# A graph and state-space stage: the row-selecting one-hot turned by TensorE, one of four gathered tiles weighted by ScalarE

### What does this kernel compute?

```python
# graph attention: one score per edge and head, summed by target node
e = leaky_relu(s_src[src] + s_tgt[tgt], 0.2)
exp_e = exp(e - max(e))
denom = segment_sum(exp_e, tgt, num_segments=n)
attn = exp_e / (denom[tgt] + 1e-16)
agg = segment_sum(proj[src] * attn[:, :, None], tgt, num_segments=n)
...
# Mamba: 16 states, a scan over the nodes in order of degree
def step(h, t):
    dA_t, dBx_t, C_t = t
    h = dA_t * h + dBx_t
    return (h, h @ C_t)
```

### What was edited?

`sel` is no longer compared on VectorE. TensorE multiplies each 128 x 128 block of `selT` with a bf16 identity, which turns it, into `work_ps`, and ScalarE copies the bank into `sel`. Of the four gathered tiles of a quad VectorE weights three, and ScalarE the fourth, one instruction for each head. GpSimd's subtraction that fed the comparison goes, and VectorE's first `gather_up` moves ahead of `read_out`. Where a step also uses `work_ps` for the next chunk (steps 1 to 11), TensorE waits for ScalarE's copy first.

```diff
+BY_DVE = QUAD - 1
...
 # GpSimd, chunk
-                        pool.wait_ge(sel_ok, START + quad_no(g, s - RING) + 1)
...
-                    nc.gpsimd.tensor_tensor(rel[:, q].rearrange("p (b m) -> p b m", b=PAIRS),
-                                            idx[:, q, :, 1].rearrange("p (b m) -> p b m", b=PAIRS),
-                                            slot_base[...].unsqueeze(2).to_broadcast([P, PAIRS, PAIR]),
-                                            ALU.subtract).then_inc(rel_ok, 1)
...
 # TensorE
+            def turn_one_hot(g, s, bank_read):
+                if not there(g, s):
+                    return
+                if bank_read is not None:
+                    pe.wait_ge(*bank_read)
+                pe.wait_ge(selT_ok, START + quad_no(g, s) + 1)
+                pe.wait_ge(sel_ok, START + quad_no(g, s))
+                for m in range(QUAD):
+                    last = nc.tensor.matmul(work_ps[:, m * P:(m + 1) * P], selT[:, s % 2, m * P:(m + 1) * P], ident_h[:], start=True, stop=True)
+                last.then_inc(turn_mm, 1)
...
             def sum_rows(g, s):
                 pe.wait_ge(weighed, START + quad_no(g, s) + 1)
+                pe.wait_ge(weighed_act, START + quad_no(g, s) + 1)
...
             def chunk(g, c, first, final):
                     target_scores(g, s + 2) if s + 2 < STATES else target_scores(g + 1, s + 2 - STATES)
+                    turn_one_hot(*after(g, s + 2), bank_read_before(g, s, first, final))
+                    if 1 <= s <= 11 and there(*after(g, s + 2)):
+                        pe.wait_ge(sel_ok, START + quad_no(g, s) + 3)
...
 # ScalarE
             def one_hot_waits(g, s):
                         act.wait_ge(st_mm, START + quad_no(g, s - 2) + 1)
+                        act.wait_ge(turn_mm, START + quad_no(g, s - 2) + 1)
...
+            def bring(g, s):
+                act.wait_ge(turn_mm, START + quad_no(g, s) + 1)
+                if there(g, s - 2):
+                    act.wait_ge(acc_mm[PAIRS - 1], START + quad_no(g, s - 2) + 1)
+                nc.scalar.activation(sel[:, s % 2].rearrange("p m n -> p (m n)"), work_ps[:], ACT.Copy).then_inc(sel_ok, 1)
...
+            def weigh_last(g, s):
+                act.wait_ge(exp_ok, START + quad_no(g, s) + 1)
+                for h in range(HEADS):
+                    feats = got[:, q, BY_DVE, h * FO:(h + 1) * FO]
+                    last = nc.scalar.activation(feats, feats, ACT.Identity, scale=got[:, q, BY_DVE, D + h:D + h + 1])
+                last.then_inc(weighed_act, 1)
...
             def chunk(g, c, first, final):
                     exponential(*after(g, s + 1))
+                    weigh_last(*after(g, s + 1))
                     save(g, s)
+                    bring(*after(g, s + 2))
...
 # VectorE
-            def select(g, s):
-                dve.wait_ge(rel_ok, START + quad_no(g, s) + 1)
-                if there(g, s - 2):
-                    dve.wait_ge(acc_mm[PAIRS - 1], START + quad_no(g, s - 2) + 1)
-                nc.vector.tensor_tensor(sel[:, s % 2], count[:].unsqueeze(1).to_broadcast([P, QUAD, P]),
-                                        rel[:, q].unsqueeze(2).to_broadcast([P, QUAD, P]), ALU.is_equal).then_inc(sel_ok, 1)
...
             def weigh(g, s):
-                feats = got[:, q, :, 0:D].rearrange("p m (h f) -> p m h f", h=HEADS)
+                feats = got[:, q, 0:BY_DVE, 0:D].rearrange("p m (h f) -> p m h f", h=HEADS)
...
             def chunk(g, c, first, final):
+                    gather_up(g, s, 0)
                     read_out(g, s)
-                    gather_up(g, s, 0)
-                    select(*ahead)
                     gather_up(g, s, 1)
```

More of the change, by code:

```diff
@@ L551, in stage_both @@
         token = sb(nc, ctx, "g_token", [P, 2])
-        count = sb(nc, ctx, "g_count", [P, P])
+        ident_h = sb(nc, ctx, "g_ident_h", [P, P], BF16)
         ones = sb(nc, ctx, "g_ones", [P, P])
@@ L564, in stage_both @@
         slot_tile = sb(nc, ctx, "g_slot_tile", [1, PAIRS_ALL], I32)
-        slot_base = sb(nc, ctx, "g_slot_base", [P, PAIRS_ALL], I32)
         slot_minus = sb(nc, ctx, "g_slot_minus", [P, PAIRS_ALL])
@@ L578, in stage_both @@
         idx = sb(nc, ctx, "g_idx", [P, RING, QUAD, 2], I32)
-        rel = sb(nc, ctx, "g_rel", [P, RING, QUAD], I32)
         got = sb(nc, ctx, "g_got", [P, RING, QUAD, ROW])
@@ L618, in stage_both @@
         target_in = sems(nc, ctx, "g", "target_in0 target_in1")
-        rel_ok, sel_ok, away_ok, selT_ok, st_mm, gz_ok, lr_ok, logit_ok, emax_ok, exp_ok, weighed = sems(
-            nc, ctx, "g", "rel_ok sel_ok away_ok selT_ok st_mm gz_ok lr_ok logit_ok emax_ok exp_ok weighed")
+        sel_ok, away_ok, selT_ok, turn_mm, st_mm, gz_ok, lr_ok, logit_ok, emax_ok, exp_ok, weighed, weighed_act = sems(
+            nc, ctx, "g", "sel_ok away_ok selT_ok turn_mm st_mm gz_ok lr_ok logit_ok emax_ok exp_ok weighed weighed_act")
         acc_mm, acc_ok = (sems(nc, ctx, "g", f"{n}0 {n}1") for n in ("acc_mm", "acc_ok"))
@@ L667, in chunk @@
                         sp.sem_inc(passed, 1)
-                        sp.wait_ge(rel_ok, START + quad_no(g, s - RING) + 1)
-                        sp.sem_inc(passed, 1)
                     for b in range(PAIRS):
@@ L705, in _ @@
             nc.gpsimd.iota(minus_p[:], [[0, 1]], base=0, channel_multiplier=-1, allow_small_or_imprecise_dtypes=True).then_inc(consts, 1)
-            nc.gpsimd.iota(count[:], [[1, P]], base=0, channel_multiplier=0, allow_small_or_imprecise_dtypes=True).then_inc(consts, 1)
             nc.gpsimd.memset(state[:], 0.0).then_inc(state0, 1)
@@ L721, in _, with split_low @@
             nc.gpsimd.memset(scratch[:, 0:USED], 0.0).then_inc(zeroed, 1)
-            def split_low(g, c, rels, uses):
+            def split_low(g, c, settles, uses):
                 mid, low = slice(BC, 2 * BC), slice(2 * BC, 3 * BC)
@@ L729, in split_low @@
                 pool.sem_inc(passed_pool, 1)
-                pool.wait_ge(rel_ok, START + rels)
+                pool.wait_ge(settled, START + settles)
                 nc.gpsimd.tensor_tensor(rest[low], dbc[low], parts[c][low], ALU.subtract).then_inc(rest_ok, 1)
@@ L743, in chunk @@
                     if first and s == RING:
-                        split_low(0, 0, RING, [1] * RING)
+                        split_low(0, 0, RING + 1, [1] * RING)
                     if there(g, s - RING):
                         pool.wait_ge(acc_mm[PAIRS - 1], START + quad_no(g, s - RING) + 1)
-                        pool.wait_ge(sel_ok, START + quad_no(g, s - RING) + 1)
                     pool.wait_ge(idx_in[q], START + 16 * PAIRS * (n + 1))
@@ L753, in chunk @@
                             in_offset=bass.IndirectOffsetOnAxis(ap=idx[:, q, m, 0:1], axis=0)).then_inc(got_in[q], 16)
-                    nc.gpsimd.tensor_tensor(rel[:, q].rearrange("p (b m) -> p b m", b=PAIRS),
-                                            idx[:, q, :, 1].rearrange("p (b m) -> p b m", b=PAIRS),
-                                            slot_base[:, bass.ds(quad_no(g, s) * PAIRS, PAIRS)].unsqueeze(2).to_broadcast([P, PAIRS, PAIR]),
-                                            ALU.subtract).then_inc(rel_ok, 1)
                     if s == STATES - 2 and not final:
-                        split_low(g + 1, 1 - c, quad_no(g, s) + 1, [n + 1, n + 1, n + 1, n])
+                        split_low(g + 1, 1 - c, quad_no(g, s) + 2, [n + 1, n + 1, n + 1, n])
             chunks(pool, chunk)
@@ L765, in _ @@
             pe.wait_ge(below_in, START + 32)
-            pe.wait_ge(consts, START + 8)
+            pe.wait_ge(consts, START + 7)
             pe.wait_ge(dve_set, START + 2)
@@ L865, in target_scores, with bank_read_before @@
                 last.then_inc(st_mm, 1)
+            def turn_one_hot(g, s, bank_read):
[8 more added lines that the diff above has]
+                last.then_inc(turn_mm, 1)
+            def bank_read_before(g, s, first, final):
+                if s == 0 or s > 12:
+                    return None
+                if s in (2, 3):
+                    return None if first else (yrow_ok, START + 2 * (g - 1) + s - 1)
+                if final or s == 1:
+                    return None
+                sem, n = {4: (xs_ok, 1), 5: (xs_ok, 2), 6: (xz_ok, 1), 7: (xz_ok, 2), 8: (z_ok, 1), 9: (z_ok, 2),
+                          10: (dbc_ok, 2), 11: (nabs_ok, 1), 12: (nabs_ok, 2)}[s]
+                return sem, START + 2 * (g + 1) + n
             def sum_rows(g, s):
@@ L876, in sum_rows, with after @@
                     last.then_inc(acc_mm[b], 1)
+            def after(g, s):
+                return (g, s) if s < STATES else (g + 1, s - STATES)
             def chunk(g, c, first, final):
@@ L914, in _ @@
             pe.wait_ge(pick_ok, START + 1)
-            pe.wait_ge(skip_ok, START + 2)
+            pe.wait_ge(skip_ok, START + 3)
             pe.wait_ge(dve_set, START + TABLES + 8)
@@ L918, in _ @@
             target_scores(0, 0)
```

(31 more changed lines are left out.)

### What does the profiler show before the change?

How to read it: one execution, slowest core, us unless ns; L and a number is a source line. 1 busy time by engine, 2 the same in 40 slices (tenths; PEclk the granted TensorE clock), 3 DMA queues, 4 the chain that set the end, 5 groups by cost and what they waited for, 6 DMA issues and landing times. The chain is left out here.

```text
span 4559.4 us, 74620 instructions
## 1 busy us (share of the span) xinstructions
PE 3407.7 (75%) x16696; PEld 2278.2 (50%) x16697; DVE 3123.6 (69%) x6068; ACT 1763.4 (39%) x3204; POOL 1849.9 (41%) x2243
## 2 busy tenths in 40 slices
PE   7886305777777777777777188888888459999998
PEld 5665303444444444444444155555555336666666
DVE  5665916999999999999999456676666323333333
ACT  3232804555555555555554023222222113333333
POOL 0000045766666666666665224343343212222222
PEclk8888557888998888888998589889899779999999
DMA  2122133444444444444457502112121162222221
GB/s 72 52 65 90 50 88 86 113 107 107 111 115 104 111 106 114 110 106 108 112 108 99 142 25 65 54 44 65 37 61 45 52 198 33 33 32 34 34 32 28
DMA packets 383489, 358.51 MB, mean 79 GB/s; under 512 B 169267, under 2 KB 342965, under 8 KB 382948
## 3 DMA queue, kind: packets, MB, share of 16 engines
q1 hardware_dynamic: 297524, 178.07, 15.8%
q0 software_dynamic: 68944, 161.55, 15.3%
q10 hardware_dynamic: 16704, 15.45, 1.3%
HBM read 281.34 MB, written 73.61 MB: 78 GB/s over the span
## 5 line engine op out<-in xcount | busy, mean ns | idle before, releaser
L751 POOL DMA_INDIRECT g_got<-t_table,g_idx x896 | 995.8, 1111 | 291.7 <-issue 272.3
L874 PE MATMUL g_acc_ps<-g_got,g_sel 128*128 128x260 f32 x1792 | 557.7, 465 | 434.7 <-DVE g_got L1290 245.7
L874 PEld LDWEIGHTS g_acc_ps<-g_got,g_sel 128*128 128x128 f32 x1792 | 388.9, 227 | 578.1 <-issue 513.0
L1223 DVE TENSOR_TENSOR_SCAN m_h<-m_decay,m_state,m_drive 128x448 f32<-128x448 f32 x448 | 511.5, 1150 | 7.1 <-issue 1.2
L2317 PE MATMUL e_h_ps<-e_w,e_xT 128*128 x848 | 401.8, 597 | 29.8 <-SPq L2267 29.8
L838 PE MATMUL m_y_ps<-m_hc,m_ident 128*128 128x448 f32 x896 | 411.8, 585 | 0.9 <-DVE m_hc L1231 0.9
L2340 PE MATMUL e_y_ps<-e_w,e_hT 128*128 x1696 | 383.8, 379 | 0.8 <-DVE e_y L2458 0.8
L1001 ACT ACTIVATE m_decay<-m_dt,m_a_neg 128x448 f32<-128x448 f32 x448 | 273.6, 659 | 156.3 <-DVE m_dt L1202 76.6
L2340 PEld LDWEIGHTS e_y_ps<-e_w,e_hT 128*128 128x128 f32 x1696 | 314.2, 190 | 39.5 <-issue 1.4
L1290 DVE TENSOR_TENSOR g_got<-g_got 128x1024 f32<-128x1024 f32 x224 | 273.6, 1221 | 28.6 <-issue 25.0
L199 POOL DMA_INDIRECT t_xs<-r_xrows,r_rank_i x49 | 47.7, 974 | 599.8 <-DVE r_rank_i L489 585.2
(11 more groups left out here) (418 smaller groups left out, 6893.7 us busy)
## 6 DMA issues: line engine op xcount, KB each, us to landing
g_target<-in_targets SPq DMA_DIRECT2D x448, 128.0 KB
e_w<-in_ffn_W SPq DMA_DIRECT2D x16, 1024.0 KB, 9.7
g_got<-t_table,g_idx POOLq DMA_INDIRECT x896
e_rows<-t_xd ACTq DMA_DIRECT2D x106, 130.0 KB, 2.1
g_idx<-in_edges SPq DMA_DIRECT2D x448, 2.0 KB
t_table<-p_tab SPq DMA_DIRECT2D x14, 462.0 KB, 4.5
p_x<-in_xT SPq DMA_DIRECT2D x14, 448.0 KB, 5.1
t_xnT<-p_xn SPq DMA_DIRECT2D x14, 448.0 KB, 2.7
```

What stands on the lines that cost most here:

```text
L751: nc.gpsimd.indirect_dma_start(out=got[:, q, m, :], out_offset=None, in_=t["table"], in_offset=bass.IndirectOffsetOnAxis(ap=idx[:, q, m, 0 ...
L874: last = nc.tensor.matmul(acc_ps[:, b, 0:D + HEADS], sel[:, s % 2, b * PAIR + m, :], got[:, q, b * PAIR + m, 0:D + HEADS], start=(m == 0), ...
L1223: nc.vector.tensor_tensor_scan(h_t[:, k, :], decay[s % 2][:, k, :], drive[:, k, :], state[:, k, s:s + 1], ALU.mult, ALU.add).then_inc(scan ...
```

### How long did it take before?

| | |
|---|---|
| median of three runs | 4565.53 us (4561.91 to 4566.19) |
| the profiled execution | 4561.1 us |
| its span in the trace | 4559.4 us |
| PE / DVE / ACT / POOL busy over the span | 3407.7 / 3123.6 / 1763.4 / 1849.9 us |
| mean granted TensorE clock | 0.867 of full speed |

### What happened to the run time?

New time over old: 0.9701, so faster.

| | before | after |
|---|---|---|
| median of four runs | 4563.72 us (4552.71 to 4566.19) | 4424.46 us (4418.75 to 4433.93) |
| ratio after / before | | 0.9701 (95%: 0.9676 to 0.9727) |
| the profiled execution | 4561.1 us | 4433.9 us |
| its span in the trace | 4559.4 us | 4431.5 us |
| mean granted TensorE clock | 0.867 | 0.887 |

A forecast was written before the change was run, and what follows sets the result against it. The prediction took VectorE as the limit, busy 765.7 of 800 us. Of 205 us gained from its shorter step, 90 were given back to ScalarE and TensorE waits: 115 us less, 4450 us, range 4375 to 4535.

The forecast's parts named there:

- VectorE sets the pace, and 0.9 to 1.0 us a step leave it.: In each of 224 steps VectorE loses the comparison and a quarter of the weighting: 200 to 220 us if it alone limits.
- ScalarE and TensorE exchange through the work bank: Steps 1 to 11: TensorE's next projection waits for ScalarE's one-hot copy, a 7.2 us loop VectorE's 6.2 us step no longer covers.
- 90 us given back: Part of the 205 us gain expected to be lost to ScalarE and TensorE waits, leaving 115 us less.
- The strongest way to the other side: Work-bank waits end half of the 224 steps a microsecond above 8 us: 112 us more, 4675 us; chance of slower 0.09.
- Steps in which ScalarE also has gates stretch further.: Where ScalarE also computes gates, steps were to stretch beyond the 7.2 us loop; no separate size given.

### Why was the prediction right, and where it was right by luck?

**The main cause.** VectorE paced the stage (14 chunks of 16 steps, numbered from 0 in each chunk), and its step got shorter in two ways: 0.9 us of work left it (its busy time went from 7.7 to 6.8 us a step), and its remaining instructions were put in an order that leaves no gap between them. Both are needed. The moved work with VectorE's old order gained 45 us (ratio 0.9899), the new order alone in the kernel before gained 45 us (0.9902), both together 139 us (0.9701): 49 us belong to neither by itself. The reason shows in the trace. In the kernel before, the comparison (L1247) stood between the two sums into `agg` (the two `gather_up`, L1298), and in most steps no time was lost there:

```profile
1611.63 0.42 DVE L1298 TENSOR_TENSOR g_agg<-g_agg,g_acc_ps 128x260 f32 x1
1611.96 0.69 DVE L1247 TENSOR_TENSOR g_sel<-g_count,g_rel 128x512 f32<-128x512 f32 x1
1612.57 0.42 DVE L1298 TENSOR_TENSOR g_agg<-g_agg,g_acc_ps 128x260 f32 x1
```

Moved away in the old order, it leaves a gap of 0.42 us between the sums; in the new order `read_out` stands there, and no gap is left. What the gap consists of is known only in part: with the second sum in a tile of its own and no wait for the first, 0.31 us of it stayed, and the kernel took 4471.7 us, about half of the way from the old order (4516.0) to the new (4424.5).

**"VectorE sets the pace, and 0.9 to 1.0 us a step leave it."** Right. In a step where nothing but VectorE binds, 7.1 us became 6.0. With the new order in place the moved work took 0.9 us of that (6.9 to 6.0), with the old order only 0.4 (7.1 to 6.7). The two halves of the work are unequal: the one-hot turned alone, in the new order, gained 121 us, the quarter of the weighting alone, in the old order, 41.

**What the prediction left out.** Its sum took the comparison's 0.71 us as time that simply goes, and it has no term for the order of the two sums and `read_out`. So it missed two things of opposite sign: the gap of 0.42 us that opens where the comparison stood, and the new order, which closes that gap and the 0.10 us ahead of `read_out` and gave 0.7 us a step. They nearly cancel, and the forecast 0.9 to 1.0 us came out as 1.1. That is luck: without the new order, of which the forecast says nothing, the kernel took 4516.0 us, 94 us more.

**"ScalarE and TensorE exchange through the work bank: a loop of 7.2 us in steps 1 to 11; 90 us given back."** The work bank is `work_ps`, which the turned one-hot shares with the next chunk's projections. The forecast loop went over TensorE's row sums, the turning, the copy, a projection and the next spread. The length was right, the carrier and the extent were not. ScalarE's timeline in the kernel after, from one copy of the one-hot to the next:

```profile
1591.38 0.57 ACT L1062 ACTIVATE g_sel<-m_work_ps 128x512 f32<-128x512 f32 x1
1594.02 0.60 ACT L1034 ACTIVATE m_yrow<-m_work_ps 112x512 f32<-112x512 f32 x1 [2.07 <-PE m_work_ps L839]
1594.52 1.22 ACT L1025 ACTIVATE m_decay<-m_dt,m_a_neg 128x448 f32<-128x448 f32 x2
1595.63 0.89 ACT L1050 ACTIVATE g_away<-g_target,g_slot_minus 128x256 bf16<-128x256 int32 x2
1596.56 0.72 ACT L1053 ACTIVATE g_selT<-g_away,g_ones 128x512 bf16<-128x512 bf16 x1
1597.19 0.29 ACT L1069 ACTIVATE g_got<-g_logit,g_shift 128x16 f32<-128x16 f32 x1
1597.52 1.06 ACT L1080 ACTIVATE g_got<-g_got 128x64 f32<-128x64 f32 x4
1598.48 0.19 ACT L1029 ACTIVATE m_state<-m_h 128x2 f32<-128x2 f32 x1
1598.58 0.57 ACT L1062 ACTIVATE g_sel<-m_work_ps 128x512 f32<-128x512 f32 x1
```

From copy to copy are 7.20 us. 2.07 of them are a wait for the product that TensorE may start only after the first copy; the rest is ScalarE's own work. The end of the exponential (1597.48) is what VectorE's next weighting waits for. So the chain that binds runs through one product of TensorE and then through ScalarE's own instructions; the forecast counted it through TensorE's row sums. It binds in steps 2, 3, 10 and 11; in steps 4 to 8 VectorE ran at its own 6.0 to 6.2 us, or its convolution covered the loop. With the turned one-hot in a bank of its own, step 3 fell from 7.2 to 6.0 us, step 10 from 7.5 to 6.1, and the kernel gained 40 us more. The strongest way to the other side, that this exchange would lengthen every second step beyond its old 8 us (4675 us), did not come: it held back four steps of 16, and those were no longer than 7.5 us.

**"Steps in which ScalarE also has gates stretch further."** Right, one step late: step 9, after the gates (ScalarE's work of steps 7 and 8 for the next chunk's scan), takes 8.9 us. ScalarE has two table loads there (1.28 us each), and VectorE waits:

```profile
1634.37 1.28 ACT L983 ACT_TABLE_LOAD   x1
...
1637.33 1.28 ACT L1025 ACT_TABLE_LOAD   x1
...
1641.31 0.29 ACT L1069 ACTIVATE g_got<-g_logit,g_shift 128x16 f32<-128x16 f32 x1
```

```profile
1641.64 0.96 DVE L1329 TENSOR_TENSOR g_got<-g_got 128x768 f32<-128x768 f32 x1 [2.48 <-ACT g_got L1069]
```

Without ScalarE's four multiplications step 9 fell to 7.2 us and the kernel gained 22 us more.

**The size of what was given back.** Had steps 2, 3, 9, 10, 11 and 12 also gained the 1.1 us of the free ones, each chunk would be about 8 us shorter, some 110 us over 14 chunks (the six took 43.7 us a chunk before; less 6 times 1.1 that is 37.1, and they take 45.1). The forecast had 90. Yet with both costs taken away the kernel gained only 49 us more: step 9 stays at 7.4 us, where VectorE still waits 1.3 us on average for ScalarE's exponential behind the table loads; step 12 stays at 7.0 us, where VectorE waits for nobody, but a scan beside GpSimd's splitting of the next chunk's numbers takes up to 2.0 us instead of 1.15; and step 14 grows from 9.6 to 10.7 us, where VectorE waits for gathered rows, read from the order of the events: GpSimd stops gathering while it splits those numbers. No run took the table loads or the splitting away.

In sum the forecast of 4450 us, 115 us less, was a gain of 205 us with 90 given back. Had every step gained the 1.1 us of the free ones, the gain would have been 1.1 x 224 = 246 us; 139 came, so some 107 were lost. The gain was 41 us larger than forecast and the loss 17 us larger and of another shape, and these two errors of opposite sign leave 24 us.

### What carries over to other kernels?

Before you take an instruction off the pacing engine, look at what stands on either side of it: if the two neighbours depend on each other, the instruction was covering a gap, and only its length less that gap is won until something else is put there. An engine with idle time on average can still set the pace where its instruction that the pacing engine waits for stands behind a new exchange with a third engine; count that engine's chain from one such point to the next, step by step. When a change and a new order come together, time each alone: here each gave 45 us and the two 139.

### What did the runs show of the hardware that was not expected?

- Two VectorE instructions of 0.42 us that add into the same array, where the second waits for a semaphore of the first, leave 0.42 us idle; with another instruction between them, all start 0.07 to 0.08 us before the one ahead ends. The Trainium skill, "VectorE: DVE Perf Modes", section "The DRAIN you can't avoid", says of a chain of copies that a semaphore after each costs nothing extra. This trace differs, with other operations: without the wait, and with the second sum in an array of its own, the gap was 0.31 us, with it 0.42. The measurement decides here; the two pairs also have a register load between them, which no run took away.
- Four multiplications of 64 columns with the scale from a tile take 336 ns each by their mean but overlap: the four together took 1.06 us.
- A VectorE scan of 448 columns took 1.15 us on average in the kernel after; the 24 that ran beside GpSimd's splitting of the next chunk's numbers took 1.39 us on average and up to 1.81, and no other scan of the same 12 chunks took more than 1.18. Why is not tested.
- TensorE's busy share of the stretch went from 73% (586.22 of 800 us) to 77% (539.14 of 700 us), 36.4 us of it the new turning products, and its granted clock from 0.88 to 0.96 of the full 2.4 GHz. No run tells how much of the gain that is; with the one-hot in a bank of its own and without ScalarE's multiplications the kernel was 49 us faster still, at 0.91 in 1600 to 2300 us.
